# A transformer block with a routed expert layer: the router's small VectorE operations interleaved with its large ones

### What does this kernel compute?

```python
q = (ln(x) @ Wq + bq).reshape(B, 512, 8, 128) + pe      # 8 query heads
k, v = split(ln(x) @ Wkv + bkv); k = k + pe             # one head, shared
probs = softmax(causal(q @ k.T / sqrt(128)))
x = x + (probs @ v) @ Wo
logits = ln(x) @ Wr                                     # 9 experts
w, idx = top_k(softmax(logits), 2); w = w / sum(w)
x = x + sum_over_chosen(w * (silu(ln(x) @ Wg[e]) * (ln(x) @ Wu[e])) @ Wd[e])
```

### What was edited?

`choose` becomes a list of single steps. They are issued between the masks of slot 6, two between one large operation and the next, and each waits just before it is issued for the step before it (`step`, `ready`) instead of just after (`link`). `take_logits` copies the logits out of PSUM ahead of slot 6's masks. A new `counted` copies ranks and counts from PSUM to a new SBUF tile `rk` in slot 7, and `place` reads that tile. `place(b - 2)` now stands in slot 0 of batch b, in five parts around the masks, instead of `place(b - 1)` at the end of slot 7; the last one inside attention, `place(B - 2)`, stands ahead of the expert rounds. TensorE issues `attend(*two, 0)` of slot 7 ahead of `project_k` and `queries` of the next batch, and `ranks` behind the transposes. GpSimd scatters in slot 0 only behind `normalise`. VectorE's loop now covers batches 2 to 5, with batches 1 and 6 written out.

```diff
-                    if not early and s < 3:
+                    if not early and s in (1, 2):
                         dispatch(b - 2, 3 * s, 3 * s + 2)
 ...
                     normalise(b, s)
-                    if not early and s < 2:
-                        dispatch(b - 2, 3 * s + 2, 3 * s + 3)
+                    if not early and s == 0:
+                        dispatch(b - 2, 0, 3)
+                    if not early and s == 1:
+                        dispatch(b - 2, 5, 6)
 ...
+                    if has_two:
+                        attend(*two, 0)
                     if s == H - 1 and not last:
                         project_k(b + 1)
                         queries(b + 1, 0)
-                    if has_two:
-                        attend(*two, 0)
-                    if s == H - 1 and not first:
-                        ranks(b - 1, not last)
                     if has_one:
                         for j in range(3):
                             transposes(*one, j)
+                    if s == H - 1 and not first:
+                        ranks(b - 1, not last)
 ...
+            def step(ins):
+                count["n"] += 1
+                ins.then_inc(dve_step, 1)
+
+            def ready():
+                dve.wait_ge(dve_step, count["base"] + count["n"])
+
 ...
+            def take_logits(b):
+                dve.wait_ge(pe_lg, b + 1)
+                dve.tensor_copy(lg[:, 0, :], r_bank(b)[:, 0:QT * E]).then_inc(dve_lg, 1)
+
+            def choose(b, k, parts=range(6)):
+
+                for part in parts:
+                    if part > 0:
+                        ready()
+                    elif k == 0:
+                        dve.wait_ge(dve_lg, b + 1)
+                    else:
+                        ready()
+                    if part == 0:
+                        step(dve.reduce_max(top[:, k, :], e3(lg[:, k, :]), AX.X))
+                    elif part == 1:
+                        step(dve.tensor_tensor(e3(iseq[:, :]), e3(lg[:, k, :]), b3(top[:, k, :]), ALU.is_ge))
+                    elif part == 2:
+                        step(dve.tensor_tensor(key[:, :], iseq[:, :], cst[:, C_REV:C_REV + QT * E], ALU.mult))
+                    elif part == 3:
+                        step(dve.reduce_max(kmax[:, :], e3(key[:, :]), AX.X))
+                    elif part == 4:
+                        step(dve.tensor_tensor(e3(oh[:, k, :]), e3(key[:, :]), b3(kmax[:, :]), ALU.is_equal))
+                    elif k == 0:
+                        step(dve.scalar_tensor_tensor(out=lg[:, 1, :], in0=oh[:, 0, :], scalar=-BIG,
+                                                      in1=lg[:, 0, :], op0=ALU.mult, op1=ALU.add))
+                    else:
+                        dve.tensor_tensor(oh_bf[:, :], oh[:, 0, :], oh[:, 1, :], ALU.add).then_inc(dve_oh, 1)
+                        dve.tensor_tensor(gap[:, :], top[:, 1, :], top[:, 0, :], ALU.subtract).then_inc(dve_gap, 1)
+
+            def counted(b):
+
                 dve.wait_ge(pe_cnt, b + 1)
-                link(dve.tensor_tensor(
-                    e3(pos[:, :]), e3(r_bank(b)[:, 64:64 + QT * E]),
-                    fill[:, :].rearrange("p (o e) -> p o e", o=1).broadcast_to((128, QT, E)), ALU.add))
-                dve.reciprocal(wrow[:, :, 0], den[:, :])
-                link(dve.tensor_tensor(
-                    posk[:, :, :], oh[:, :, :],
-                    pos[:, :].rearrange("p (o n) -> p o n", o=1).broadcast_to((128, TOPK, QT * E)), ALU.mult))
-                dve.tensor_tensor(wrow[:, :, 1], e2[:, :], wrow[:, :, 0], ALU.mult)
-                link(dve.reduce_sum(slot_f[:, :, :].rearrange("p k t -> p (k t)"),
-                                    posk[:, :, :].rearrange("p k (t e) -> p (k t) e", e=E), AX.X))
-                dve.tensor_copy(payload[:, :, :, D + 1], wrow[:, :, :])
-                link(dve.tensor_tensor(fill[:, :], fill[:, :], r_bank(b)[:, 128:128 + E], ALU.add))
-                dve.sem_inc(dve_placed, 1)
-                dve.tensor_copy(slot[:, :, :], slot_f[:, :, :]).then_inc(dve_slot, 1)
+                dve.tensor_copy(rk[:, :], r_bank(b)[:, 64:128 + E]).then_inc(dve_placed, 1)
+
+            def place(b, parts=range(5)):
+
+                for part in parts:
+                    if part == 0:
+                        if isinstance(b, int) and b == B - 1:
+                            dve.wait_ge(pool_e2, 1)
+                        else:
+                            dve.wait_ge(act_e2, b + 1)
+                        dve.tensor_scalar(den[:, :], e2[:, :], 1.0, None, ALU.add)
+                        dve.wait_ge(dve_placed, b + 2)
+                        step(dve.tensor_tensor(
+                            e3(pos[:, :]), e3(rk[:, 0:QT * E]),
+                            fill[:, :].rearrange("p (o e) -> p o e", o=1).broadcast_to((128, QT, E)), ALU.add))
+                    elif part == 1:
+                        ready()
+                        dve.reciprocal(wrow[:, :, 0], den[:, :])
+                        step(dve.tensor_tensor(
+                            posk[:, :, :], oh[:, :, :],
+                            pos[:, :].rearrange("p (o n) -> p o n", o=1).broadcast_to((128, TOPK, QT * E)), ALU.mult))
+                    elif part == 2:
+                        ready()
+                        dve.tensor_tensor(wrow[:, :, 1], e2[:, :], wrow[:, :, 0], ALU.mult)
+                        step(dve.reduce_sum(slot_f[:, :, :].rearrange("p k t -> p (k t)"),
+                                            posk[:, :, :].rearrange("p k (t e) -> p (k t) e", e=E), AX.X))
+                    elif part == 3:
+                        ready()
+                        dve.tensor_copy(payload[:, :, :, D + 1], wrow[:, :, :])
+                        step(dve.tensor_tensor(fill[:, :], fill[:, :], rk[:, 64:64 + E], ALU.add))
+                    else:
+                        ready()
+                        dve.tensor_copy(slot[:, :, :], slot_f[:, :, :]).then_inc(dve_slot, 1)
 ...
-            def body(b, first, last, odd):
+            def body(b, first, last, odd, placing=True):
                 at = count["n"]
                 for s in range(H):
                     one = (b, s - 1) if s else (b - 1, H - 1)
 ...
                         queries(b, s + 1)
                     elif not last:
                         x_rest(b + 1)
+                    if s == H - 2 and not first:
+                        take_logits(b - 1)
                     for qt in range(QT):
+                        if s == 0 and placing:
+                            place(b - 2, (qt,))
                         masked(b, s, qt)
+                        if s == H - 2 and not first:
+                            choose(b - 1, qt // 3, ((0, 1), (2, 3), (4, 5), (0, 1))[qt])
+                    if s == 0 and placing:
+                        place(b - 2, (4,))
                     if s == H - 1 and not last:
                         keys(b + 1, 1 - odd)
                         queries(b + 1, 0)
 ...
                             moments(b - 1, 1, stats2, mv2)
                         if s == 4:
                             norm_mid(b - 1)
-                        if s == 6:
-                            choose(b - 1, 0)
-                            choose(b - 1, 1)
                     if s in (0, 3):
                         values(b, {0: 0, 3: 4}[s])
                     inverse(b, s)
+                    if s == H - 2 and not first:
+                        choose(b - 1, 1, (2, 3))
                     if has_one:
                         weights_rest(*one)
+                    if s == H - 2 and not first:
+                        choose(b - 1, 1, (4, 5))
+                    if s == H - 1 and not first:
+                        counted(b - 1)
                     if s == H - 1 and not last:
                         key_rest(b + 1, 1 - odd)
                     if first:
 ...
                             tile_rows(True, EARLY)
                         if last and s == 5:
                             early_tiles()
-                        if s == H - 1:
-                            place(b - 1)
-                assert first or last or count["n"] - at == STEPS
+                assert first or last or not placing or count["n"] - at == STEPS
 ...
-            body(0, True, False, 0)
+            body(0, True, False, 0, False)
+            body(1, False, False, 1, False)
             count["base"], count["n"] = count["n"], 0
             before = count["base"]
-            with dve.Fori(1, B - 2, 2) as b:
-                count["base"], count["n"] = (b - 1) * STEPS + before, 0
-                body(b, False, False, 1)
-                body(b + 1, False, False, 0)
-            count["base"], count["n"] = before + (B - 2) * STEPS, 0
+            with dve.Fori(2, B - 2, 2) as b:
+                count["base"], count["n"] = (b - 2) * STEPS + before, 0
+                body(b, False, False, 0)
+                body(b + 1, False, False, 1)
```

(21 more changed lines are left out.)

### What did one profiled run look like?

How to read it: one execution, slowest core, us unless ns; L and a number is a source line. 1 busy time by engine, 2 the same in 40 slices (tenths; PEclk the granted TensorE clock), 3 DMA queues, 4 the chain that set the end, 5 groups by cost and what they waited for, 6 DMA issues and landing times.

```text
span 636.3 us, 13509 instructions
## 1 busy us (share of the span) xinstructions
PE 597.2 (94%) x3915; PEld 523.4 (82%) x3916; DVE 415.9 (65%) x1342; ACT 402.7 (63%) x1079; POOL 428.5 (67%) x515
## 2 busy tenths in 40 slices
PE   8999999999989999998999999999988899999991
PEld 6788888788768878876887888778878899999990
DVE  5767776777666776875767777777656633433454
ACT  3877777677657768765776876677654355445440
POOL 5998974597469648836974885686464765545555
PEclk9999999999999999999999999999999999999995
DMA  9222500000000000000000000002355689778895
GB/s 268 90 58 92 125 2 2 6 31 1 2 15 21 1 0 26 8 1 10 26 0 1 22 13 1 9 26 69 138 204 187 232 306 322 269 261 270 276 350 147
DMA packets 41420, 61.80 MB, mean 97 GB/s; under 512 B 5808, under 2 KB 27024, under 8 KB 41360
## 3 DMA queue, kind: packets, MB, share of 16 engines
q1 hardware_dynamic: 36464, 50.99, 24.2%
q0 software_dynamic: 4608, 9.51, 4.6%
q10 hardware_dynamic: 288, 0.66, 0.3%
HBM read 18.44 MB, written 13.86 MB: 51 GB/s over the span
## 4 chain that ended last, share of the span: by engine, by line
PE 72%; DVE 10%; issue 6%; ACT 5%; POOL 4%; DMA 2%; SPq 1%; POOLq 0%; DVEq 0%; ACTq 0%
PE bank L611 13%; PE bank L615 12%; PE bank L612 12%; PE bank L719 8%; PE bank L921 6%; PE bank L740 5%; PE bank L744 3%; PE bank L738 2%; PE bank L736 2%; PE bank L737 2%; PE bank L690 2%; PE bank L745 2%; POOL y_dram L578 1%; DMA qT_in<-y_dram 1%; PE bank L886 1%
## 5 line engine op out<-in xcount | busy, mean ns | idle before, releaser
L1008 ACT ACTIVATE pr<-pr,nmax 128x128 f32<-128x128 f32 (+3 forms) x256 | 141.9, 555 | 96.4 <-DVE nmax L1209 96.0
L506 POOL TENSOR_TENSOR pr<-pr,rinv 128x128 f32<-128x128 f32 (+2 forms) x192 | 115.3, 629 | 43.5 <-DVE rinv L1216 43.1
L1209 DVE CUSTOM_DVE_ANT_0 pr<-bank,cst 128x128 f32<-128x128 f32 (+3 forms) x256 | 114.1, 487 | 5.2 <-issue 2.0
L719 PEld LDWEIGHTS bank<-cst,pr 128*128 128x128 f32 x640 | 73.1, 141 | 21.1 <-issue 8.9
L499 POOL TENSOR_TENSOR qT<-qT_in,qT 128x512 fp32r<-128x512 f32 x64 | 82.6, 1290 | 5.2
L497 POOL CAST qT<-qT_in 128x512 fp32r<-128x512 f32 x64 | 39.6, 619 | 67.8 <-DVE qT_in L1197 67.6
L719 PE MATMUL bank<-cst,pr 128*128 128x128 f32 x640 | 81.2, 273 | 2.9 <-DVE nmax L1209 2.9
L1197 DVE SCALAR_TENSOR_TENSOR qT_in<-bank,bq_sb,pe_sb 128x512 f32<-128x512 f32 x64 | 47.9, 749 | 46.9 <-PE bank L615 39.9
L484 POOL DMA_INDIRECT xs_dram<-payload,slot x64 | 63.5, 992 | 17.3 <-issue 15.0
L611 PE MATMUL bank<-kT,qT 128*128 128x256 f32 (+2 forms) x192 | 70.0, 364 | 1.4 <-POOL qT L499 0.8
L612 PE MATMUL bank<-kT,qT 128*128 128x256 f32 (+2 forms) x192 | 64.9, 338 | 0.0
(11 more groups left out here) (207 smaller groups left out, 1552.6 us busy)
## 6 DMA issues: line engine op xcount, KB each, us to landing
wq_sb<-wgu_sb SPq DMA_DIRECT2D x20, 352.0 KB
wvo_sb<-wgu_sb SPq DMA_DIRECT2D x20, 352.0 KB
kT<-wgu_sb SPq DMA_DIRECT2D x20, 352.0 KB
vwh<-wgu_sb SPq DMA_DIRECT2D x10, 352.0 KB
vwl<-wgu_sb SPq DMA_DIRECT2D x10, 352.0 KB
wgu_in<-xs_dram SPq DMA_DIRECT2D x20, 130.0 KB, 2.4
xs<-xs_dram SPq DMA_DIRECT2D x20, 130.0 KB, 2.9
x_all<-L_attn_x SPq DMA_DIRECT2D x8, 256.0 KB, 5.2
```

What stands on the lines that cost most here:

```text
L506: pool.tensor_tensor(p, p, rinv[:, h % 2, qt:qt + 1].broadcast_to((128, (qt + 1) * 128)), ALU.mult).then_inc(pool_pn, 1)
L719: last = pe.transpose(t_bank[j][:, n * 128:(n + 1) * 128], pr[:, h % 2, PR[qt] + kt * 128:PR[qt] + (kt + 1) * 128], ident)
L1008: act.activation(p, p, ACT.Exp, bias=nmax[:, h % 2, qt:qt + 1], scale=-1.0, accum_out=rsum[:, h % 2, qt:qt + 1]).then_inc(act_p, 1)
L1209: dve.tensor_tensor_reduce(out=pr[:, h % 2, PR[qt]:PR[qt + 1]], in0=s_bank[qt], in1=cst[:, C_MASK + T - w:C_MASK + T], scale=-SCALE, scala ...
```

### How fast was the old version?

| | before |
|---|---|
| median of 3 runs | 642.43 us (638.9 to 642.78) |
| profiled execution, its own time | 638.14 us |
| its span | 636.3 us |
| TensorE matmul busy | 597.2 us (94%) |
| VectorE busy | 415.9 us (65%) |
| ScalarE busy | 402.7 us (63%) |
| GpSimd busy | 428.5 us (67%) |
| mean granted TensorE clock | 0.99 of full speed |
| chain that ended last | PE 72%, DVE 10%, issue 6%, ACT 5%, POOL 4% |

### What was predicted before the run?

TensorE was taken to set the time, with VectorE work mattering only where TensorE waits for it. Terms of -6, -1.5, -2.7, -1.5 and +5.3 summed to -6.4 us; the forecast was 636.5 us, range 631 to 642.5.

### Faster or slower?

Run time went up by 1.4%.

| | before | changed |
|---|---|---|
| median | 642.61 us (638.9 to 644.09, 4 runs) | 650.92 us (648.9 to 654.37, 4 runs) |
| span of the profiled execution | 636.3 us | 647.1 us |
| its granted TensorE clock | 0.99 | 0.985 |

The ratio of changed to before is 1.0138, with a 95% interval of 1.0092 to 1.0185: the change makes the kernel slower, by 8.3 us in the medians and by 10.8 us in the profiled spans. What follows accounts for the 10.8 us.

A forecast was written before the change was run, and what follows sets the result against it.

The forecast's parts named there:

- Spreading the choosing itself brings little: VectorE's choosing: spreading it was to bring little, since it delays the masks and so ScalarE's exponentials; no size given.
- The hole at the key product, about -6 us: TensorE's wait before the next batch's key product: four ready attention products fill it, seven batches at 0.8 to 1.0 us.
- The slow restart: TensorE, after its 0.81 us wait: the next batch's key product starts slowly, 0.47 us instead of 0.23.
- The way to slower that it named: Filled hole returns as later keys, only 2.7 us gained; late scatters and queued stores cost 8: 648 us; slower: 0.07.
- The wait for the placing, -1.5 us: TensorE within a batch: 0.20 us of waiting for placing, plus a slow restart, disappears six times, -1.5 us.
- The loop's jumps, -2.7 and -1.5 us: VectorE's two-batch loop: one jump instead of two, -2.7 us; VectorE reaches the remaining one about 1.5 us earlier, -1.5.
- The transition, +5.3 us: From attention to experts: batch 6's placing moves behind the first expert split, delaying scatters, release and second normalisation, about +5.3 us.

### Why was the prediction wrong?

The forecast was 636.5 us, range 631 to 642.5; the kernel took 650.92 us. (Its terms sum to -6.4 us, which from 642.43 us is 636.0; no term stands for the other 0.5.) Below, a slot is one of the eight parts of a batch's attention, counted on TensorE from the first score matmul of one head to that of the next. The main cause of the slowdown is the choosing of the experts, split into small VectorE steps between the attention masks of slot 6: with it put back as one block behind the masks and everything else left as changed, the kernel took 637.0 us, a span of 635.8 instead of 647.1. Point by point:

- **"Spreading the choosing itself brings little."** This is the step that failed. It was taken as near zero; it costs 12.5 us in slot 6 over seven batches. The prediction looked only at the places where TensorE already waited; it named the delay (later masks, later exponentials on ScalarE) and gave it no price. The chain is: fourth mask, its exponential, three evacuations of transposes in ScalarE's order, the first scores of the next slot. In the kernel before that chain ended 0.19 us before the scores began, so it had almost no slack, while the small steps behind the masks held up only the key product, where TensorE stood 0.81 us. With the steps in front of the mask, the chain ends 2.0 us later and TensorE idles 1.77 us in a middle batch. With this part alone in the kernel before, the time was 649.24 us.
- **The size of the delay.** About half of it (0.92 of 1.94 us) comes from one step with two SBUF inputs, the product `key`, that takes 1.10 us instead of 0.20 because a subtraction on GpSimd is under way; the rest fits the steps' own time. With that subtraction left out for the one head concerned, the step took 0.18 us, slot 6 fell from 7.27 to 6.35 us and the span by 5.0 us. The Trainium skill, in "SBUF — State Buffer", section "Who interferes with whom", says that a VectorE instruction with two SBUF inputs contends with a GpSimd instruction that reads SBUF, calls the ports that the two share "an exclusive lock", and says that the order of issue decides who blocks. The trace agrees: `key` ended at 339.79, 0.05 us after the subtraction. The masks, which take one input from PSUM, kept their length: 0.69 us for 128x512, also at 336.16 in the kernel before, where such a subtraction (335.66 to 336.95) was under way all the time.
- **The hole at the key product, about -6 us.** TensorE stood 0.81 us once in a batch ahead of the next batch's key product, and four ready attention products were to fill this. The mechanism was right and the size nearly: slot 7 is 6.9 us shorter in the sum. It comes from TensorE's order, as it stays when choosing and placing are both put back as blocks. The slow restart that the prediction added (0.47 us instead of 0.23) compares a length with a distance: from the first key product to the next it was 0.31 us, where 0.23 is usual. The gain falls in six batches, 1.15 us each; batch 0 had hardly a hole (7.32 us before, 7.26 now).
- **The way to slower that it named.** The filled hole was to come back as later keys, leaving only 2.7 us of gain, and late scatters with queued result stores were to cost 8, giving 648 us. The hole stayed filled, and the transition cost 5.8 us. That 648 lies near the measured time is luck: the time was lost elsewhere.
- **The wait for the placing, -1.5 us.** TensorE's 0.20 us of waiting for it, early in each batch, vanished, but slot 0 did not become shorter: 7.78 to 7.90 us in most batches, against 7.81 to 8.03 before, and 8.30 against 7.81 in batch 1. In its place TensorE waits 0.68 us for the split of the keys, which takes 1.50 us instead of 0.69 as it now meets GpSimd's subtraction. Measured about 0.
- **The loop's jumps, -2.7 and -1.5 us.** One jump of VectorE's loop was to go, and VectorE to reach the other earlier. Right: two jumps lengthened slot 0 by about 2.85 us each (10.70 and 10.67 against 7.83), the one that remains by 1.65 (9.48 against 7.83), together about -4.1. The stall as such is the same: from the start of the last instruction ahead of a jump to the first behind it 3.02 and 3.06 us before, 3.06 now. The Trainium skill, in "Runtime: NRT & Kernel Launch", section "Instruction fetch mechanics", says that a taken branch to a target outside the loaded window forces a fetch before work goes on. The rows agree so far as they show VectorE waiting at each jump for nothing else that the profile shows; they don't show the fetch.
- **Missing: slots 2 and 3, +4.8 us, and slot 1 of the last batch, -1.6 us.** The later placing moves all scatters of slot 0 behind the softmax products on GpSimd, whose queue then runs full until slot 3. With every placing and scatter put back, on top of the two parts that cost most, all these slots returned to their old lengths (within 0.05 us).
- **The transition, +5.3 us.** The placing of batch 6 was to come behind the first expert tile's split, and scatters, release and second normalisation with it. Right: from the start of the last attention slot to the end the kernel takes 5.8 us more, the normalisation of the last batch waits 6.0 us longer, and with the last placing alone put back the span fell by 6.4 us, to 640.7.

By size, +12.5, -6.9, +5.8, +4.8, -4.1, -1.6 and +0.3 for the rest make the 10.8 us of span. With the choosing as a block and the last placing early, the kernel took 629.28 us, 2.1% under the kernel before (ratio 0.9788, interval 0.973 to 0.9846): the two bad parts hid a good change. Of the 5.8 us of the transition, TensorE's matmuls are busy 1.8 us longer (164.15 against 162.35), with a granted clock of 0.72 over 8 us where it was 1.00 before; so by estimate 1.8 us are the lower clock and 4.0 us idle time.

### What carries over to other kernels?

An engine at 65% busy has room only where nothing behind it is in a hurry: before small operations are spread among large ones, follow what the large ones release, engine by engine, to the limiting one, and read the slack there (here 0.19 us, and the chain was made 2.0 us longer). A wait at the limiting engine can be filled with ready work of its own, as one reordering on TensorE did here for 6.9 us, without breaking it up at its source. When a step moves in time, look at what the other engines do in its new place (a 0.2 us operation became 1.1 us beside a GpSimd one), and follow the last iteration too, where the queue behind the step is no longer hidden.

### What did the runs show of the hardware that was not expected?

- A VectorE operation of 0.20 us with both inputs in SBUF took 1.10 us when it met a GpSimd subtraction of 1.29 us, in each middle batch, and 0.18 us without it; the key split went from 0.69 to 1.50 us in the same way.
- The same stall of VectorE at the jump of its loop (2.85 to 2.90 us) cost 2.85 us of a slot in the kernel before, at full granted clock. In the kernel with placing as a block it was followed by a granted clock of 0.60 and 0.55 over 8 us, and two slots were 5.7 us longer than in an ordinary batch (12.64 and 8.53 against 8.45 and 6.99). In the kernel before with the spread choosing alone, one of its two jumps was followed by 0.78 and 0.79 over 8 us, the other, of the same length, lengthened its slot no more than before (10.67 us).
- The idle time that the profile shows at the jump depends on what ran last: 1.56 to 1.76 us behind a key split of 1.50 us, 2.85 to 2.90 behind a cast of 0.17. From the start of that last instruction to the first behind the jump it was 3.02 to 3.08 us at nine of the ten jumps of all kernels, 3.27 at the tenth.
